# One weight product for the second attention's latents, and a first norm normalised by ScalarE alone

## The edit

The product of (b_wk + b_wv) with b_wd is made once, inside the first mixture, in three small float32 products, and the second projection multiplies the normed tokens by it directly. The split of the second attention's up weights moves from the start of the second projection into four units of the first mixture. The order of the queries, sides and key pieces in the second projection is new on every engine. In the first norm ScalarE normalises both halves and VectorE copies the first turned half out; the clearing of the value buffer's extra columns moves from the first norm into the first projection, on GpSimd in both.

```diff
 # norm_phase
-    by_dve = range(1 if chunks > 1 else 0, chunks)
+    by_dve = () if start else range(1 if chunks > 1 else 0, chunks)
+    copied_by_dve = range(chunks - 1) if start else ()
...
+            for k in copied_by_dve:          # VectorE, after the statistics
+                dve.wait_ge(turned, per * (k + 1))
+                nc.vector.tensor_copy(xnT[:, chunk(k)], bank(4 + k)[:, 0:width]).then_inc(xnT_ready, 1)
...
-            if start:                        # GpSimd; the same two lines now stand in project_first
-                nc.gpsimd.memset(v_group[:, :, :, :, D:D + 1], 1.0)
-                nc.gpsimd.memset(v_group[:, :, :, :, D + 1:], 0.0)
 # project_second, TensorE
             for k in range(chunks):
-                nc.tensor.matmul(bank(k), w["b_wk"][:, :], xnT[:, chunk(k)], start=True, stop=False)
-                nc.tensor.matmul(bank(k), w["b_wv"][:, :], xnT[:, chunk(k)], start=False, stop=True).then_inc(kv_ps, 1)
-                query(2 * k)
-                query(2 * k + 1)
-                pe.wait_ge(kv_ready, k + 1)
-                nc.tensor.matmul(bank(k)[0:LROWS, :], w["b_wd"][:, :], kv[:, chunk(k)], start=True, stop=True)\
+                nc.tensor.matmul(bank(k)[0:LROWS, :], w_latent[:, :], xnT[:, chunk(k)], start=True, stop=True)\
                     .then_inc(lat_ps, 1)
-            for s in range(2 * chunks, STACKS2):
+            for s in range(VALUES):
                 query(s)
-            pe.wait_ge(weight_split, 1)
             for j, (s, c) in enumerate(jobs):
+                if j == 2:
+                    for later in range(VALUES, STACKS2):
+                        query(later)
+                    pe.wait_ge(value_ready, STACKS2)
                 pe.wait_ge(side_split[c], 1)
...
 # project_second, ScalarE (VectorE: decay, query, split and stack in the matching order)
-            nc.scalar.activation(wu_high[:, :, :], w["b_wu"][:, :, :], ACT.Copy, scale=low(LROWS, MLATW))
...
+            side(0)
+            query(0)
+            side(1)
+            query(1)
+            query(2)
+            query(3)
+            take(0)
+            query(4)
+            take(1)
+            query(5)
+            side(AGAIN)
+            query(6)
+            query(7)
             act.wait_ge(raw_ready, chunks)
             nc.scalar.activation(plain_high[:, :], raw[:, :], ACT.Copy, scale=low(LROWS, MSIDE)).then_inc(plain_taken, 1)
+            for j in range(2, len(jobs)):
+                take(j)
 # project_second, GpSimd
-            for s in range(2 * chunks):
+            for s in range(STACKS2):
                 query(s)
             pool.wait_ge(plain_taken, 1)
             nc.gpsimd.tensor_tensor(plain3[:, :], raw[:, :], plain_high[:, :], ALU.subtract).then_inc(plain_split, 1)
-            for s in range(2 * chunks, STACKS2):
-                query(s)
 # moe_phase (first mixture only)
+    LATENT_AT, WU_AT, WU_PARTS = 14, UNITS + MOVE_AT + 5, 4
...
+            def turn_key_and_value():        # TensorE, in unit LATENT_AT
+                nc.tensor.matmul(behind[:, 0:C], w["b_wk"][:, :], ident[:, :], start=True, stop=False)
+                nc.tensor.matmul(behind[:, 0:C], w["b_wv"][:, :], ident[:, :], start=False, stop=True)
+            def latent_weights():            # TensorE, in unit LATENT_AT + 2
+                nc.tensor.matmul(behind[:, C:C + LROWS], kv_turned[:, :], w["b_wd"][:, :], start=True, stop=True)
...
+                if begun and u in range(WU_AT, WU_AT + WU_PARTS):      # ScalarE
+                    nc.scalar.activation(wu_high[:, side, some], w["b_wu"][:, side, some], ACT.Copy,
+                                         scale=w["factors"][0:LROWS, MLATW:MLATW + 1]).then_inc(wu_taken, 1)
...
+                    if u in range(WU_AT, WU_AT + WU_PARTS):            # VectorE
+                        nc.vector.scalar_tensor_tensor(out=wu3[:, side, some], in0=w["b_wu"][:, side, some], scalar=LS,
+                                                       in1=wu_high[:, side, some], op0=ALU.mult, op1=ALU.subtract)
```

More of the change, by code:

```diff
@@ L141, in kernel_program @@
                     norm_phase(nc, phase("norm1", norm), x_tok, KT, w, xnT, bank,
-                               start=(ins["x"], v_group, q_stack, ident_loaded, first_loaded,
+                               start=(ins["x"], q_stack, ident_loaded, first_loaded,
                                       [(w[k], first[k][0]) for k in first], later_loaded,
@@ L151, in kernel_program @@
         x_own = keep("x_own", [P, KT, C], F32)
+        w_latent = keep("w_latent", [P, LROWS], F32)
+        wu3 = keep("wu3", [LROWS, 2, WU2], F16)
         with ExitStack() as scope:
@@ L154, in kernel_program @@
                       loads=(second_loaded, [(w[k], second[k][0]) for k in second]),
-                      over=[phases[n] for n in ("norm1", "project1", "attention1")], begun=(begun, attn_first, x_own))
+                      over=[phases[n] for n in ("norm1", "project1", "attention1")], begun=(begun, attn_first, x_own, w_latent, wu3))
         with ExitStack() as layer:
@@ L163, in kernel_program @@
             attn_tok = lb("attn_tok2", [P, OWN, NG, HG, D], F32)
-            keys = DecayedKeys(nc, w, lb("wu3", [LROWS, 2, WU2], F16), lb("sides3", [LROWS, 2, KPOS2 * P], F16), k_stack)
+            keys = DecayedKeys(nc, w, wu3, lb("sides3", [LROWS, 2, KPOS2 * P], F16), k_stack)
             with ExitStack() as scope:
@@ L169, in kernel_program @@
                     norm_phase(nc, phase("norm3", norm, "norm1"), x_own, KT, w, xnT, bank)
-                project_second(nc, phase("project2", scope, "project1"), w, xnT, v_group, q_flat, q_stack, keys, bank,
-                               x_halves[:, :, :].rearrange("p x t -> p (x t)").bitcast(F32),
+                project_second(nc, phase("project2", scope, "project1"), w, w_latent, xnT, v_group, q_flat, q_stack, keys, bank,
                                x_tok[0:LROWS, :, :].rearrange("p t c -> p (t c)"))
@@ L231, in norm_phase @@
         if start:
-            x_in, v_group, q_stack, ident_loaded, first_loaded, first, later_loaded, later = start
+            x_in, q_stack, ident_loaded, first_loaded, first, later_loaded, later = start
             @block.sync
@@ L365, in _ @@
             for k in range(chunks):
+                if k in copied_by_dve:
+                    continue
                 act.wait_ge(turned, per * (k + 1))
@@ L512, in _, with project_second @@
                     op0=ALU.mult, op1=ALU.add)
-def project_second(nc, ph, w, xnT, v_group, q_flat, q_stack, keys, bank, kv, raw):
+        @block.gpsimd
+        def _(pool):
+            nc.gpsimd.memset(v_group[:, :, :, :, D:D + 1], 1.0)
+            nc.gpsimd.memset(v_group[:, :, :, :, D + 1:], 0.0)
+def project_second(nc, ph, w, w_latent, xnT, v_group, q_flat, q_stack, keys, bank, raw):
     chunks = T // BANK
@@ L527, in project_second @@
     plain3 = ph.sb("plain3", [LROWS, T], F16)
-    wu_high = ph.sb("wu_high", [LROWS, 2, WU2], F16)
     VALUES = 4
@@ L533, in project_second @@
     taken = ph.sb("k_high_of_low_rows", [P, TAKEN, BANK], F16)
-    (kv_ps, kv_ready, lat_ps, raw_ready, plain_taken, plain_split, weight_high, weight_split, q_ps, value_ready,
+    (lat_ps, raw_ready, plain_taken, plain_split, q_ps, value_ready,
      q_taken_ready, q_stacked, k_ps, k_taken_ready, k_stacked, v_ps, placed, cleared) = ph.sem(
-        "kv_ps", "kv_ready", "lat_ps", "raw_ready", "plain_taken", "plain_split", "weight_high", "weight_split", "q_ps",
+        "lat_ps", "raw_ready", "plain_taken", "plain_split", "q_ps",
         "value_ready", "q_taken_ready", "q_stacked", "k_ps", "k_taken_ready", "k_stacked", "v_ps", "placed", "cleared")
@@ L575, in _ @@
             for k in range(chunks):
-                nc.tensor.matmul(bank(k), w["b_wk"][:, :], xnT[:, chunk(k)], start=True, stop=False)
-                nc.tensor.matmul(bank(k), w["b_wv"][:, :], xnT[:, chunk(k)], start=False, stop=True).then_inc(kv_ps, 1)
-                query(2 * k)
-                query(2 * k + 1)
-                pe.wait_ge(kv_ready, k + 1)
-                nc.tensor.matmul(bank(k)[0:LROWS, :], w["b_wd"][:, :], kv[:, chunk(k)], start=True, stop=True)\
+                nc.tensor.matmul(bank(k)[0:LROWS, :], w_latent[:, :], xnT[:, chunk(k)], start=True, stop=True)\
                     .then_inc(lat_ps, 1)
-            for s in range(2 * chunks, STACKS2):
+            for s in range(VALUES):
                 query(s)
-            pe.wait_ge(weight_split, 1)
             for j, (s, c) in enumerate(jobs):
+                if j == 2:
+                    for later in range(VALUES, STACKS2):
+                        query(later)
+                    pe.wait_ge(value_ready, STACKS2)
                 pe.wait_ge(side_split[c], 1)
-                if j == 2:
-                    pe.wait_ge(value_ready, STACKS2)
                 keys.product(key_bank(j), s, c).then_inc(k_ps, 1)
@@ L601, in _ @@
         def _(act):
```

(79 more changed lines are left out.)

## The program it belongs to

```python
x = x + attn_a(layernorm(x))      # causal attention, 2 x 1024 tokens, 128 channels, 16 heads
x = x + ffn(layernorm(x))         # mixture of 64 experts (6 chosen) and a shared one
x = x + attn_b(layernorm(x))      # decayed attention, below
x = x + ffn(layernorm(x))         # the same mixture

def attn_b(x):
    q, k, v = x @ W_q, x @ W_k, x @ W_v
    latent_kv = (k + v) @ W_down_kv              # 128 -> 32
    k_rec, v_rec = latent_kv @ W_up_k, latent_kv @ W_up_v
    scores = (q @ k_rec.T) / sqrt(128) * exp(-0.01 * |t - t'|)
    return (softmax(scores) @ v_rec) @ W_o
```

## The kernel as it stood

| | |
|---|---|
| time, median of 3 (lowest to highest) | 509.33 us (508.86 to 509.39) |
| profiled execution, span on its slowest core (no time of its own beside it) | 506.8 us |
| spans of the eight cores | 503.1 to 506.8 us |
| busy in that span: TensorE, VectorE, ScalarE, GpSimd | 84%, 70%, 60%, 37% |
| granted TensorE clock, the two dies | 0.922, 0.926 |

### One profiled run, no edit

One profiled execution on the slowest core, in us unless ns is written; L12 is line 12 of the kernel. 1 busy time (PEld: TensorE's weight loads), 2 busy tenths in 40 slices (PEclk: granted clock), 3 DMA queues, 4 the chain that ended last, 5 costly groups with the idle time before them and its releaser, 6 DMA issues. The chain is left out here.

```text
span 506.8 us, 8036 instructions; the slowest of 8 cores (503.1 to 506.8 us)
## 1 busy us (share of the span) xinstructions
PE 426.1 (84%) x2619; PEld 205.3 (41%) x2619; DVE 353.9 (70%) x964; ACT 306.2 (60%) x556; POOL 186.1 (37%) x218
## 2 busy tenths in 40 slices
PE   1866999899997799999999999656558878956996
PEld 0322433233333254444444444233314444534884
DVE  5499899898977567697657556556778777026674
ACT  2675886398986665755555555346326775844664
POOL 9005366032621236455555555434101011201564
PEclk9976899799999999999999999959576999985998
DMA  6335331203100081000000000000200000000000
GB/s 125 98 85 115 89 80 33 62 18 78 49 1 1 1 202 54 3 0 1 0 2 1 0 1 0 1 1 0 42 0 1 2 1 1 2 0 2 1 2 12
DMA packets 11594, 14.80 MB, mean 29 GB/s; under 512 B 2432, under 2 KB 10112, under 8 KB 11232
## 3 DMA queue, kind: packets, MB, share of 16 engines
q1 hardware_dynamic: 11552, 14.29, 11.7%
HBM read 12.53 MB, written 0.13 MB: 25 GB/s over the span
## 5 line engine op out<-in xcount | busy, mean ns | idle before, releaser
L2169 POOL TENSOR_TENSOR hl_moe<-hidden_moe,hh_moe 128x512 f16<-128x512 f32 (+1 forms) x99 | 98.9, 999 | 93.9 <-ACT hh_moe L1967 92.9
L1967 ACT ACTIVATE hh_moe<-hidden_moe 128x512 f16<-128x512 f32 (+1 forms) x99 | 55.5, 560 | 78.8 <-DVE hidden_moe L2117 76.9
L2117 DVE TENSOR_TENSOR hidden_moe<-ps,gated_moe 128x512 f32<-128x512 f32 (+1 forms) x96 | 57.9, 603 | 53.9 <-DVE gated_moe L2109 42.7
L1161 ACT ACTIVATE prob_attention<-ps 128x512 f32<-128x512 f32 x144 | 75.2, 606 | 23.6 <-PE ps L1109 23.3
L1084 PE MATMUL ps<-k_stack,q_stack 128*128 128x512 f16 (+1 forms) x192 | 56.1, 364 | 8.6 <-DVE half_max_attention L1254 4.5
L1254 DVE CUSTOM_DVE_ANT_0 junk_attention<-ps,w_causal 128x512 bf16<-128x512 f32 (+3 forms) x128 | 54.9, 484 | 5.1 <-PE ps L1084 4.8
L2109 DVE SCALAR_TENSOR_TENSOR gated_moe<-ps,act_g_moe 128x512 f32<-128x512 f32 (+1 forms) x96 | 57.0, 594 | 1.6 <-ACT act_g_moe L1989 1.1
L1989 ACT ACTIVATE act_g_moe<-ps 128x512 f32<-128x512 f32 (+1 forms) x99 | 50.5, 511 | 3.7 <-PE ps L1664 3.7
L1109 PE MATMUL ps<-q_stack,k_stack 128*128 128x512 f16 (+2 forms) x192 | 50.8, 342 | 1.3 <-ACT prob_attention L1161 1.0
L1662 PE MATMUL ps<-x_halves,wh 128*128 128x512 f16 x132 | 50.0, 379 | 0.0
L1663 PE MATMUL ps<-x_halves,wl 128*128 128x512 f16 x132 | 50.0, 379 | 0.0
(11 more groups left out here) (250 smaller groups left out, 719.1 us busy)
## 6 DMA issues: line engine op xcount, KB each, us to landing
raw_weights_attention<-in_experts SPq DMA_DIRECT2D x33, 192.0 KB, 2.7
w_pick<-in_pick SPq DMA_DIRECT2D x1, 1024.0 KB, 15.7
q_stack<-q_flat SPq DMA_DIRECT2D x16, 64.0 KB, 2.0
w_k_decay<-in_k_decay SPq DMA_DIRECT2D x1, 960.0 KB, 12.2
w_b_wu<-in_b_wu SPq DMA_DIRECT2D x1, 864.0 KB, 8.7
x_tok<-in_x SPq DMA_DIRECT2D x2, 256.0 KB, 4.1
q_stack<-max_neg_attention SPq DMA_DIRECT2D x32, 1.0 KB
w_b_wq<-in_b_wq SPq DMA_DIRECT2D x1, 512.0 KB, 6.6
```

What stands on the lines that cost most here:

```text
L1161: nc.scalar.activation(prob[:, n % PROBS, i, 0:width], bank(S_BANKS + t % ST_BANKS)[:, 0:width], ACT.Exp, scale=scale).then_inc(exp_done, 1)
L1967: nc.scalar.activation(hh[:, u % RING, :], hidden[:, u % RING, :], ACT.Copy).then_inc(high_done, 1)
L2117: nc.vector.tensor_tensor(hidden[:, u % RING, :], turn_bank("P", u)[:, 0:width], gated[:, u % RING, :], ALU.mult)\
L2169: nc.gpsimd.tensor_tensor(hl[:, u % RING, :], hidden[:, u % RING, :], hh[:, u % RING, :], ALU.subtract)\
```

## Forecast, written ahead of the run

The prediction gave each of three changed stretches its own limit: VectorE's tiles in the first norm, ScalarE-VectorE alternation in the second projection, TensorE in the first mixture. 509.3 - 2.8 + 0.2 - 3.0 + 0.9 = 504.6 us, between 502.0 and 507.4.

## Timing with the edit

Faster: a run takes 1.1% less time than it did.

The changed kernel takes 503.39 us (median of 4 runs, 502.64 to 503.77) against 509.10 us before, a ratio of 0.9885 with a 95% interval of 0.9870 to 0.9901: 5.7 us less. The profiled execution spans 501.7 us on its slowest core.

What follows compares the result with a forecast made beforehand.

Steps and rivals of the forecast that it cites:

- The first norm: First norm: ScalarE ends the second half at about 11.15 instead of 13.97, so all that follows starts some 2.8 us earlier.
- nothing else is left to wait for: End of the first norm: nothing else is left to do by then, so the full 2.8 us carries on.
- The clearing in the first projection: First projection: the value buffer's clearing, moved to where GpSimd has nothing else, costs 0.2 us through VectorE.
- The first mixture: First mixture: TensorE is busy 5.00 of 5.00 us, so three small float32 products add about 0.9 us.
- The split of the up weights: First mixture: the split's quarters should fit in gaps of ScalarE (2.53 of 5 us busy) and VectorE (3.26).
- The second projection: Second projection: ends near 360.2 instead of 363.2, so 3 us is kept.
- the second half of the latents: Second projection: copied at about 341.3 instead of 350.20, some 9 us earlier, with one product for each half.
- the new order of the queries and key pieces: Second projection: one fixed interleaving with a handoff at nearly every step; most of the 9 us isn't kept, only 3.
- VectorE's share of the six key pieces: Second projection: the six key pieces take 3.69 us on ScalarE and as much on VectorE.
- The strongest way to the other side: Second projection keeps nothing and the split's quarters delay the mixture's hidden rows by 5 us: 512.6 us; slower given 0.06.

## Looking back

### Why the prediction came out as it did

The forecast was 504.6 us, faster, and the time is 503.39, inside the range of 502.0 to 507.4. The main cause of the 5.7 us is two shorter stages. With the first norm's part alone the kernel took 506.84 us, 2.3 less than the 509.16 before (1.4 to 3.3 with its interval). The rest, about 3.4 us, is the second attention's part, and what carries it is the one weight product: with the two products, the copy and the third product put back and everything else changed, the kernel took 507.48 us, 4.1 more than the changed one (the kernel before took 509.1 to 509.2 beside each). By the lengths of the stages the two parts are worth 3.2 and 2.5 us, which the intervals of the times don't tell from 2.3 and 3.4.

**The first norm, forecast at -2.8 us.** The mechanism held: ScalarE ends its eight tiles at 10.75 us where VectorE's four ended at 13.97 beside GpSimd's clearing, and the first projection starts 3.2 us earlier as a mean of eight cores. The step that failed is the claim that nothing else is left to wait for. The first projection's weights are, and its first product is now released by the landing of the last of them on two of the eight cores: at 12.75 us on the slowest core, where four of the others start at 12.1, and at 13.54 on the slowest core with this part alone. The time kept 2.3 us.

VectorE's four tiles took 4.91 us beside the clearing and 1.12 us in the third norm, where GpSimd clears nothing. The Trainium skill, "SBUF — State Buffer", section "Who interferes with whom", has VectorE and GpSimd share a pair of ports, which a tensor_scalar in its two-port mode and a GpSimd operation take from each other for a whole instruction. The trace agrees: the scaling of the query weights took 0.43 us alone and 2.49 us when it met the moved 2.59 us clearing, and it ended 0.3 us after the clearing did. The first norm's part is three edits in one, and no run moved the clearing alone: how much of the gain that would have given, with VectorE still normalising its half, stays open.

**The clearing in the first projection, forecast at +0.2 us.** It cost nothing: that stage took 21.9 us before and 21.8 after, since TensorE and ScalarE have other work until the slowed operand is wanted.

**The first mixture, forecast at +0.9 us.** The price is real and was set too high, as an estimate that rested on no row: TensorE's starts give 0.64 us for the three small products, and the stage goes from 142.8 to 143.5 on four cores (144.8 on the other four, with a granted clock of 0.86 to 0.87 for ten microseconds). The split of the up weights was rightly called free there: taken out of the mixture again it left that stage at 143.4, and the second projection grew by 0.9 us, to 24.4.

**The second projection, forecast at -3.0 us, measured at -3.2.** The size is right, but the way to it was half wrong, so that the two agree is in part luck. I started from the second half of the latents, 9 us earlier, which came true, and let the new order of the queries and key pieces take 6 of them back. With the order of before put back the stage took 23.3 us instead of 23.5, though the second half's latents then came at 8.0 us and not at 4.3, and VectorE took them only 1.3 us later. So neither that half nor the order matters. Nor was it the products alone that held the second half back, as I had read it: in that run its one product was done 5.4 us into the stage, and ScalarE came to copy it at 7.4, after the first half's sides. (The forecast also priced VectorE's share of the six key pieces like ScalarE's 3.69 us; it took 3.36 before.)

What matters is the first half's latents, which come 4.7 us earlier on the slowest core (2.6 us after the stage's start instead of 7.3; the other cores had 6.5 to 6.9 before). With the two products, the copy and the third product put back they came at 6.6 to 8.2 us, by core, and the last value followed 18.7 us later on each of the eight. That chain, through ScalarE, VectorE, TensorE and GpSimd, runs for 18.5 us before and 20.0 after; 4.7 less 1.5 is the 3.2 that was kept. Most of the 1.5 goes with TensorE's granted clock. On seven cores of the changed kernel it stood at 0.50 for the first 4.7 to 5.6 us of the stage, and VectorE waited 0.7 us for the first query's product and then took 1.69 us for a split beside a GpSimd subtraction. On the core where the clock rose after 3.1 us the wait was gone, the split took 1.21 us, the chain 18.9 and the stage 22.5.

**The strongest way to the other side** (512.6 us) had two conditions, a second projection that keeps nothing and a split of the up weights that delays the mixture by 5 us. Neither came: the stage kept 3.2 us, and TensorE shows no gap beside the split.

Open is why the chain is as long as it is. The profile shows no engine busy for more than 13.8 of the 22.6 us, and two rounds of 2.26 us in which ScalarE and VectorE work strictly in turn; but the order of before, which has no such rounds, took 23.3 us as well. Part of it is in the program's own order: TensorE waits 6.2 us for the last query before it makes the third key piece, and ScalarE takes the latents' high half for the values behind all eight queries, 12.9 us after its input is there. No run changed that.

### What to carry to other kernels

A stage that alternates between engines can be a chain of nearly fixed length, as here: price a change there by when its first input arrives, not by how much work goes or how early the last input comes, and read the granted clock of its first microseconds on every core before you compare. Work moved into the gaps of a stage that another engine fills was free here, with no gap on that engine, while work put on the filling engine cost its own duration. When a stage is shortened at the start of a kernel, look for the load that was hidden behind it.

### What the runs showed of the hardware

Cores that do the same work in one execution differ by more than either part of this change: with the first norm put back, undisturbed cores of one profile spanned 499.3 to 503.8 us. The spread comes from several stages: the causal attention took 139.0 to 140.7 us there, the second projection 22.6 to 23.7. In the second projection it goes with the granted clock: on three of these cores it rose from 0.50 to 1.00 3.2 to 3.3 us into the stage, which took 22.6 to 22.7, and on the other three after 5.1 to 5.9 us, and the stage took 23.7. What sets the attention's spread was not tried. With the slowest core as the metric a part's worth in time (2.3 us for the first norm alone) and in the mean stage (2.8) need not agree; here the interval of the time, 1.4 to 3.3 us, holds both.

The weights of the first projection landed at different times on cores of one program: with the first norm's part in, cores that waited for w_bv started that projection between 12.0 and 14.2 us over the profiles.
